# A vision tower with a state space block: convolution moved to TensorE, state sums by transposes, one more product on GpSimd

## What was changed

In passes 1 to 3 the convolution is done by TensorE: ScalarE copies the projection as it is to SBUF (`raw`), four products with diagonal matrices of the four weights (`cmm`, the matrices built once by `cdiag`) add the taps in PSUM, and the SiLU takes the bias and reads PSUM. Pass 0 keeps the old form. In passes 0 and 1 the sum over states is made by transposes with the state as the stationary operand (4 blocks of 112 columns, or 3 of 114) that add up in PSUM, turned; ScalarE copies the sum (`yt`) and TensorE turns it back (`yback`). The product u B of 4 states of 16 instead of 3 goes to GpSimd. The SiLU of the gate is written into the buffer of the gated output, so that one buffer less is held and the SiLU waits for the output products of the pass before; the normed rows have 4 slots for 7 tiles, with a wait where a slot is used again. All places in the list of steps are new (almost all of them are left out below).

```diff
@@ -50,7 +50,11 @@
 NB = N // ROWS
 XBUF, STBUF, RATES = 4, 6, 3
 UBANK, YBANK = RATES, RATES + 1
-POOLED = (3, 9, 14)
+TURNED = (0, 1)
+XSLOTS = 4
+YROWS = 114
+POOLED = (2, 6, 10, 14)
+CONVOLVED = (1, 2, 3)
 SPREAD_G = [(0, 0), (0, 1), (0, 2), (0, 3), (1, 0), (1, 1)]
...
@@ -118,7 +126,7 @@
     half = s % 2
     steps = []
     for c in range(IC):
-        steps += [(name, s, c) for name in ("inp", "tap", "conv", "silu")]
+        steps += [(name, s, c) for name in (("inpr", "raw", "cmm", "silu") if s in CONVOLVED else ("inp", "tap", "conv", "silu"))]
     steps += [("tsm", s), ("ts", s), ("save", s)]
@@ -151,7 +159,7 @@
         if s % 2 == 0:
             steps.append(("ext", i))
         steps += [("cmul", i), ("ssum", i)]
-    return steps + [("ysum", s, c), ("gated", s, c)] + [("glast", s, c)] * (s % 2)
+    return steps + [("yt", s, c), ("yback", s, c)] * (s in TURNED) + [("ysum", s, c), ("gated", s, c)] + [("glast", s, c)] * (s % 2)

...
@@ -180,49 +188,50 @@
 AT = dict(
...
-    gate1=[925, 939, 955, 962, 969, 1018],
...
-    gate2=[1362, 1381, 1428, 1440, 1444, 1466],
...
+    cdiag=[54, 113, 184],
...
+    gate1=[1029, 1039, 1050, 1067, 1052, 1080],
...
+    gate2=[1325, 1357, 1369, 1435, 1474, 1482],
...
 )
...
@@ -278,7 +287,7 @@
             elif name == "ssum":
                 s, c, n = unit(key[0])
                 if n == 0:
-                    use(("y", s, c), YBANK, [("ysum", s, c)])
+                    use(("y", s, c), YBANK, [("yt" if s in TURNED else "ysum", s, c)])
             else:
...
@@ -405,10 +414,10 @@

         SLOT = GB * (LONG + 1)
         WIDE = GB * LONG
-        SSM_WORDS = 2 * IC * WIDE + 3 * IC * WIDE + 2 * WIDE + 2 * N * WIDE + STBUF * SLOT + UNITS * GB
+        SSM_WORDS = 2 * IC * WIDE + 2 * IC * WIDE + 2 * WIDE + 2 * N * WIDE + STBUF * SLOT + UNITS * GB
         ssm_mem = sb("ssm_mem", [128, SSM_WORDS])
         cs = Carve(ssm_mem)
-        hh, sg, yg = cs(128, [2, IC, WIDE]), cs(128, [IC, WIDE]), cs(128, [IC, WIDE])
+        hh, yg = cs(128, [2, IC, WIDE]), cs(128, [IC, WIDE])
         us = cs(128, [WIDE])
...
@@ -457,6 +468,12 @@

             n = LEN[s % 2] + 1
             return ap[:, 0:GB * n].rearrange("p (b t) -> p b t", t=n)
+
+        def y_blocks(s):
+
+            if s % 2 == 0:
+                return [(1 + b * (LEN[0] + 1), LEN[0]) for b in range(GB)]
+            return [(b * (YROWS - 1), YROWS) for b in range(3)]

...
@@ -681,26 +698,52 @@
                         mm = pe.matmul(ps(name, g, p)[0:TT, (j - a) * D:(j - a + 1) * D], gT[:, hc, (j - a) * TT:(j - a + 1) * TT], wfo[:, hc, :],
                                        start=hc == 0, stop=hc == HC - 1)
                     mm.then_inc(sems[name], 1)
-                elif name in ("inp", "ginp"):
+                elif name == "ginp":

                     s, c = key
                     g, half = divmod(s, 2)
                     a, b = TILES[half]
-                    cc = c + (IC if name == "ginp" else 0)
+                    ready(name, s, c)
+                    for p in range(2 * half, 2 * half + 2):
+                        pe.wait_ge(*done("turn3", g, p))
+                    for e in range(2):
+                        mm = pe.matmul(ps(name, s, c)[:, 0:width(s)], winp[:, e, I + c * 128:I + (c + 1) * 128], xT[0:DH, e, a * TT:b * TT], start=e == 0, stop=e == 1)
+                    mm.then_inc(sems[name], 1)
+                elif name in ("inp", "inpr"):
+
+                    s, c = key
+                    g, half = divmod(s, 2)
+                    a, b = TILES[half]
                     ready(name, s, c)
                     if s == c == 0:
                         pe.wait_ge(begun[3], W_MIXER)
                     for p in range(2 * half, 2 * half + 2):
                         pe.wait_ge(*done("turn3", g, p))
                     to = ps(name, s, c)[:, 0:width(s)].rearrange("p (b j t) -> p b j t", b=GB, t=TC)
-                    if name == "inp" and half:
+                    if half:
                         wide = ps(name, s, c)[:, 0:width(s) + GB * HALO].rearrange("p (b t) -> p b t", b=GB)
                         to = wide[:, :, HALO:].rearrange("p b (j t) -> p b j t", t=TC)
                     for e in range(2):
-                        mm = pe.matmul(to, winp[:, e, cc * 128:(cc + 1) * 128], tile_columns(e, a, b), start=e == 0, stop=e == 1)
-                    if name == "inp" and half:
+                        mm = pe.matmul(to, winp[:, e, c * 128:(c + 1) * 128], tile_columns(e, a, b), start=e == 0, stop=e == 1)
+                    if half:
                         for e in range(2):
-                            mm = pe.matmul(wide[:, :, 0:HALO], winp[:, e, cc * 128:(cc + 1) * 128], tile_columns(e, a - 1, a)[:, :, 0, TC - HALO:], start=e == 0, stop=e == 1)
+                            mm = pe.matmul(wide[:, :, 0:HALO], winp[:, e, c * 128:(c + 1) * 128], tile_columns(e, a - 1, a)[:, :, 0, TC - HALO:], start=e == 0, stop=e == 1)
+                    mm.then_inc(sems[name], 1)
+                elif name == "cmm":
+
+                    s, c = key
+                    ready(name, s, c)
+                    pe.wait_ge(*done("raw", s, c))
+                    if s == CONVOLVED[0]:
+                        pe.wait_ge(*done("cdiag", c))
+                    to, n = images(ps(name, s, c), s), LEN[s % 2]
+                    for m in range(K - 1, -1, -1):
+                        if s % 2:
+                            past = hh[:, 1, c, 0:width(s) + GB * HALO].rearrange("p (b t) -> p b t", b=GB)[:, :, m:m + n]
+                            mm = pe.matmul(to, cdiag[:, c, m, :], past, start=m == K - 1, stop=m == 0)
+                        else:
+                            past = images(hh[:, 0, c, :], s)[:, :, 0:n - HALO + m]
+                            mm = pe.matmul(to[:, :, HALO - m:], cdiag[:, c, m, :], past, start=m == K - 1, stop=m == 0)
                     mm.then_inc(sems[name], 1)
@@ -731,7 +774,21 @@
                     if n == 0:
                         ready("y", s, c)
                     pe.wait_ge(*done("cmul", i))
+                    if s in TURNED:
+                        for q, (at, rows) in enumerate(y_blocks(s)):
+                            mm = pe.matmul(bank[0:rows, YBANK, q * 128:(q + 1) * 128], st[:, i % STBUF, at:at + rows], ident[:],
+                                           start=n == q == 0, stop=n == N - 1 and q == len(y_blocks(s)) - 1, is_transpose=True)
+                        mm.then_inc(sems[name], 1)
+                        continue
                     pe.matmul(images(bank[:, YBANK, :], s), ident[:], carried(st[:, i % STBUF, :], s)[:, :, 1:], start=n == 0, stop=n == N - 1).then_inc(sems[name], 1)
+                elif name == "yback":
+
+                    s, c = key
+                    ready(name, s, c)
+                    pe.wait_ge(*done("yt", s, c))
+                    for q, (at, rows) in enumerate(y_blocks(s)):
+                        mm = pe.transpose(ps(name, s, c)[:, at:at + rows], yT[0:rows, q * 128:(q + 1) * 128], ident[0:rows, 0:rows])
+                    mm.then_inc(sems[name], 1)
                 elif name == "op":
...
@@ -867,8 +924,10 @@
                 elif name in ("norm1", "norm2", "norm3"):
                     g, p = key
                     act.wait_ge(*done(f"coef{name[4]}", g, p))
+                    if name == "norm1" and (g or p >= 2):
+                        act.wait_ge(*(done("tr3", g, p - 2) if p >= 2 else done("tr3", g - 1, p + 2)))
                     for j in range(*PAIRS[p]):
-                        ins = act.activation(xln[:, j, :], h[:, g, j, :], ACT.Identity, scale=one(RSTD, j), bias=one(SHIFT, j))
+                        ins = act.activation(xln[:, j % XSLOTS, :], h[:, g, j, :], ACT.Identity, scale=one(RSTD, j), bias=one(SHIFT, j))
                     ins.then_inc(sems[name], 1)
@@ -889,6 +948,26 @@
                     src = ps("inp", s, c)
                     now = src[:, 0:width(s) + GB * HALO].rearrange("p (b t) -> p b t", b=GB)[:, :, HALO:] if s % 2 else images(src, s)
                     act.activation(images(hh[:, s % 2, c, :], s), now, ACT.Identity, scale=cw[:, c, K - 1:K], bias=cvec[:, 0, c:c + 1]).then_inc(sems[name], 1)
+                elif name == "cdiag":
+
+                    c, = key
+                    if c == 0:
+                        act.wait_ge(begun[3], W_MIXER)
+                    for m in range(K):
+                        ins = act.activation(cdiag[:, c, m, :], ident[:], ACT.Copy, scale=cw[:, c, m:m + 1])
+                    ins.then_inc(sems[name], 1)
+                elif name == "raw":
+
+                    s, c = key
+                    act.wait_ge(*done("inpr", s, c))
+                    if s >= 2:
+                        act.wait_ge(*done("gated", s - 2, c))
+                    n = width(s) + GB * HALO * (s % 2)
+                    act.activation(hh[:, s % 2, c, 0:n], ps("inpr", s, c)[:, 0:n], ACT.Copy).then_inc(sems[name], 1)
```

(59 more changed lines are left out.)

92 lines of the change are left out of this document (44 added, 48 removed).

## The computation

```python
def _L1_attn_ref(input_states, in_proj_w, conv_w, conv_b, x_proj_w, dt_proj_w, dt_proj_b, A_log, D, out_proj_w, alpha, feature_gating):
    I, N = A_log.shape                      # 384 channels, 16 states
    proj = jnp.einsum('bsd,ed->bse', input_states, in_proj_w)
    hidden, gate = jnp.split(proj.transpose(0, 2, 1), 2, axis=1)
    h = jax.lax.conv_general_dilated(hidden, conv_w, window_strides=(1,), padding=[(K - 1, 0)], dimension_numbers=('NCH', 'OIH', 'NCH'), feature_group_count=I)   # K = 4
    h = silu(h + conv_b[None, :, None])
    ssm_p = jnp.einsum('bis,ei->bse', h, x_proj_w)
    ts, Bm, Cm = jnp.split(ssm_p, [R, R + N], axis=-1)
    dt = jax.nn.softplus(jnp.einsum('bsr,ir->bsi', ts, dt_proj_w) + dt_proj_b).transpose(0, 2, 1)
    dt = dt.at[:, :, -1].multiply(alpha[None, :])
    A = -jnp.exp(A_log.astype(jnp.float32))
    dA = jnp.exp(A[None, :, None, :] * dt[:, :, :, None])
    dBu = dt[:, :, :, None] * Bm[:, None, :, :] * h[:, :, :, None]
    def step(state, xs):
        dA_t, dBu_t, C_t = xs
        state = dA_t * state + dBu_t
        return state, jnp.einsum('bin,bn->bi', state, C_t)
    ...
    y = (y + h * D[None, :, None]) * silu(gate)
    y = y.at[:, :, -1].multiply(feature_gating[None, :])
    return jnp.einsum('bis,di->bsd', y, out_proj_w)

h = _L0_tok_ref(x, L0_tok_W)                              # x: 64 images, 196 tokens of 768 values, width 192
h = h + _L0_attn_ref(_layernorm(h, axis=-1), ...)         # fast-weight attention
h = h + _L0_ffn_ref(_layernorm(h, axis=-1), ...)          # GELU feed-forward, 192 to 768 to 192
h = h + _L1_attn_ref(_layernorm(h, axis=-1), ...)         # the state space block above
h = h + _L1_ffn_ref(_layernorm(h, axis=-1), ...)          # quantized feed-forward
return h
```

## Where the time went without the edit

| | before |
|---|---|
| time, median of 3 runs | 474.05 us (473.46 to 475.83) |
| the profiled execution | 475.66 us |
| span of the slowest core in it | 473.8 us |
| PE busy | 419.6 us (89%) |
| DVE busy | 381.0 us (80%) |
| ACT busy | 358.1 us (76%) |
| POOL busy | 307.1 us (65%) |

### One profiled run, no edit

How to read it: one execution, slowest core, us unless ns; L and a number is a source line. 1 busy time by engine, 2 the same in 40 slices (tenths; PEclk the granted TensorE clock), 3 DMA queues, 4 the chain that set the end, 5 groups by cost and what they waited for, 6 DMA issues and landing times. The chain is left out here.

```text
span 473.8 us, 6948 instructions; the slowest of 8 cores (461.7 to 473.8 us)
## 1 busy us (share of the span) xinstructions
PE 419.6 (89%) x1961; PEld 297.8 (63%) x1961; DVE 381.0 (80%) x739; ACT 358.1 (76%) x797; POOL 307.1 (65%) x422
## 2 busy tenths in 40 slices
PE   2699999999999999999999999989788967668875
PEld 2598999986657677668857776744333535334544
DVE  0205536136599999999999999999998999999986
ACT  0124614456999979899898999898899899978775
POOL 0000004211598897899967889978788898988853
PEclk9859999999999999999999999999997998979956
DMA  7992103000690000790000690000057100000002
GB/s 223 233 220 85 31 2 116 1 1 0 212 368 29 1 0 1 191 310 0 0 2 5 215 386 22 2 0 1 1 158 254 58 2 0 1 1 1 15 1 89
DMA packets 17976, 38.39 MB, mean 81 GB/s; under 512 B 3617, under 2 KB 13505, under 8 KB 17842
## 3 DMA queue, kind: packets, MB, share of 16 engines
q1 hardware_dynamic: 16210, 37.73, 25.7%
q10 hardware_dynamic: 1728, 0.21, 0.5%
HBM read 36.53 MB, written 1.40 MB: 80 GB/s over the span
## 5 line engine op out<-in xcount | busy, mean ns | idle before, releaser
L1344 POOL TENSOR_TENSOR ssm_mem<-ssm_mem 128x448 f32<-128x448 f32 (+1 forms) x192 | 179.0, 947 | 26.7 <-ACT ssm_mem L952 17.5
L1177 DVE TENSOR_TENSOR_SCAN ssm_mem<-bank,ssm_mem 128x452 f32<-128x452 f32 (+1 forms) x192 | 180.6, 964 | 3.3 <-ACT bank L939 2.5
L734 PE MATMUL bank<-ssm_mem,ident 128*128 128x448 f32 (+1 forms) x384 | 157.3, 525 | 19.5 <-POOL ssm_mem L1344 14.0
L939 ACT ACTIVATE bank<-ssm_mem,amat 128x448 f32<-128x448 f32 (+1 forms) x192 | 109.0, 579 | 9.1 <-DVE ssm_mem L1177 7.6
L734 PEld LDWEIGHTS bank<-ssm_mem,ident 128*128 128x128 f32 x384 | 67.8, 195 | 73.7 <-POOL ssm_mem L1344 42.7
L1165 DVE TENSOR_TENSOR ssm_mem<-bank,ssm_mem 128x448 f32<-128x448 f32 (+1 forms) x156 | 82.5, 547 | 6.5 <-ACT bank L946 3.2
L1291 POOL TENSOR_TENSOR small<-small,nhalf 112x2 f32<-112x2 f32 (+1 forms) x24 | 17.1, 711 | 58.9 <-ACT small L866 58.9
L1333 POOL TENSOR_TENSOR ssm_mem<-ssm_mem 128x448 f32<-128x448 f32 (+1 forms) x36 | 36.6, 1017 | 11.9 <-PE bank L734 6.9
L939 ACT ACT_TABLE_LOAD x33 | 42.3, 1283 | 0.8 <-DVE bank L1154 0.2
L700 PE MATMUL bank<-xT,winp 96*128 96x448 f32 (+1 forms) x96 | 35.4, 497 | 1.3 <-issue 1.3
L671 PEld LDWEIGHTS bank<-xT,wfi 96*128 96x128 f32 x192 | 33.1, 190 | 4.8 <-issue 1.9
(11 more groups left out here) (160 smaller groups left out, 705.8 us busy)
## 6 DMA issues: line engine op xcount, KB each, us to landing
ssm_mem<-rows_scratch SPq DMA_DIRECT2D x15, 896.0 KB, 11.3
ssm_mem<-rows_scratch SPq DMA_DIRECT2D x16, 672.0 KB, 7.3
front_mem<-in_xt SPq DMA_DIRECT2D x6, 672.0 KB, 12.0
out_tiles<-h SPq DMA_DIRECT2D x6, 168.0 KB, 2.1
ssm_mem<-in_q_in SPq DMA_DIRECT2D x1, 768.0 KB, 15.9
front_mem<-in_xt SPq DMA_DIRECT2D x2, 336.0 KB, 3.6
ssm_mem<-in_x0t SPq DMA_DIRECT2D x1, 588.0 KB, 4.8
wtok<-in_w_tok SPq DMA_DIRECT2D x1, 576.0 KB, 6.0
```

What stands on the lines that cost most here:

```text
L734: pe.matmul(images(bank[:, YBANK, :], s), ident[:], carried(st[:, i % STBUF, :], s)[:, :, 1:], start=n == 0, stop=n == N - 1).then_inc(sem ...
L939: act.activation(carried(ps(name, i), s)[:, :, 1:], images(dt[:, c, :], s), ACT.Exp, scale=amat[:, c, n:n + 1]).then_inc(sems[name], 1)
L1177: dve.tensor_tensor_scan(st[:, i % STBUF, 0:n], bank[:, i % RATES, 0:n], st[:, i % STBUF, 0:n], 0.0, ALU.mult, ALU.add).then_inc(sems[name ...
L1344: pool.tensor_tensor(part, part, images(bc[:, 1, n, :], s), ALU.mult).then_inc(sems[name], 1)
```

## Measured

The kernel now needs 1.1% less time.

| | before | after |
|---|---|---|
| time, median of 6 runs each, on the same chip | 474.58 us (472.67 to 477.89) | 468.91 us (466.12 to 471.32) |
| ratio | | 0.9892, 95% interval 0.9851 to 0.9934 |
| the profiled execution | 475.66 us | 471.32 us |
| span of the slowest core in it | 473.8 us | 469.4 us |

The kernel became 1.1% faster, about 5 us. The page of the kernel after, its slowest core: busy times, and the parts of the 40 slices that answer to those of before.

A forecast was written before the change was run, and what follows sets the result against it. VectorE was taken to bound the scans, then TensorE at 247 us; with remaining waits the stretch takes about 251 us instead of 260, front and tail unchanged, so 474 - 9 = 465 us, range 456 to 474.

The forecast's parts named there:

- VectorE bounds the scans: Scans, 140 to 400 us: VectorE, busy 254 of 260 us, bounds the stretch; PE at 240, ACT 236 and POOL 222 cap relief.
- VectorE loses 23 us: Scans: three quarters of the shifted taps, about 16.5 us, and 12 products u B, 6.6 us, leave VectorE, which falls to 231.
- TensorE ends 7 us up and becomes the longest at 247 us: Scans: transposes save TensorE 24 us, diagonal products add 28 and turning back 3, making it the longest engine at 247 us.
- The turned sums: State sums of passes 0 and 1: four transposes replacing 0.92 us and three replacing 0.72 save TensorE 24 us.
- The diagonal products: Convolution of passes 1 to 3 on TensorE: 24 products of 336 and 12 of 448 columns add 28 us.
- Turning back: Turned state sums of passes 0 and 1: turning them back adds 3 us to TensorE.
- the remaining waits cost as little as before: Scan stretch: with the waits that remain it takes about 251 us instead of 260, with TensorE longest at 247.
- the front stays as it is: Before 140 us: the front, like the tail after 400 us, keeps its length.
- The way to the other side: State sums: transposes don't overlap, cost 0.26 us each; TensorE rises over 30 us, kernel about 485 us; slower had chance 0.08.
- A rival that fell: Row loads, from a follow-up forecast: their waits are what is left of the expected gain; without them 455 to 462 us.

## Review

### Why the prediction was right in its direction and high in its size

The prediction was 465 us, 9 us less. The direction, and VectorE as an engine whose load counts, held; 5 us came, with an interval of 3.1 to 7.1 us.

**The main cause.** The change takes work from VectorE, which was nearly full in the scans, and it comes in an order of steps (and with shared buffers) that suits the moved work but leaves VectorE idle for longer. As medians of the eight cores, VectorE's work in the four passes fell by 15.6 us (305.6 to 290.0), its idle time there rose by 12.9 (7.2 to 20.1), and the passes got 3.0 us shorter; the scans also started 2 us sooner. Each move carries a part of the gain: putting the convolution back on VectorE, all else as changed, cost 13 us (ratio to before 1.0165 in place of 0.9892); putting the state sums back as products cost 17 us (1.0246); three products on GpSimd in place of four cost 5.5 us (1.0010). All three undone left the new order alone, at 1.0521, 25 us over the kernel before, with VectorE idle for 27.8 us in place of 7.2. So the moves of work are worth 30 us in the new order, and the new order with its buffers takes 25 of them back. It can't be left out either: the sums and the products moved in the old order, with the convolution left on VectorE, took 1.0604, and the same work in the new order 1.0165.

**That VectorE bounds the scans: right for half of them before the change, and for one pass after it.** It was busy for 254 of 260 us, but a mean over the passes hides that TensorE was as full in passes 0 and 1: in core 2 it was busy for 83.7 of 86.3 and 68.2 of 68.7 us, VectorE for 81.2 and 67.8. VectorE alone was full in passes 2 and 3. After, the four engines lie within 8 us of each other in the slowest core from 140 to 400 us of time (TensorE 242.0, VectorE 238.5, ScalarE 235.3, GpSimd 234.1), and in pass 0 of core 2 the fullest has 80.0 of 84.4 us. Only pass 3 is still VectorE's (70.7 of 71.8 us), and there its work fell by no more than 0.5 us.

**That VectorE loses 23 us: too high.** Its busy time fell by 16.8 us in the slowest cores (381.0 to 364.2) and by 16.3 in core 2's passes. With each moment of VectorE counted once, the taps fell by 15.5 us (16.5 forecast) and the products by 4.1 (6.6 forecast), as the 547 ns of a record overlap those beside it; the scans, which nobody touched, took 1.6 us more.

**That TensorE ends 7 us up and becomes the longest at 247 us: this step failed.** It was busy for 242.0 us in the stretch of 260, 1.5 up. Three terms made the step. The turned sums were to save 24 us and saved 26: one of four transposes took 0.54 us (estimate 0.64) and one of three 0.43 (estimate 0.49), but the products that they replaced were cheaper too, 0.87 and 0.65 us at a granted clock of 1.00, where the estimate took the means of 0.92 and 0.72 over passes of which the later ran at a lower clock. The diagonal products, priced like state sums at 28 us, took 14.6 + 9.4 = 24.0. Turning back took its 3 us. Together that is 1 us more, not 7. The fall of TensorE's whole busy time by 5 us in the slowest cores isn't the moves' alone: in core 2 the sums of passes 2 and 3, which stayed as they were, took 81.9 us in place of 86.6, at a granted clock of 0.98 and 0.95 in these passes in place of 0.94 and 0.86. That TensorE is what would bind next was right: with the sums put back as products it was busy for 89.7 of 90.6 us and 76.8 of 77.1 us in passes 0 and 1 of core 2, and VectorE's waits for sums grew from 7.7 to 20.2 us.

**That the remaining waits cost as little as before (251 us for 247 of work): this step failed too, and it is the larger miss.** The sum took the fullest engine's work plus 4 us. VectorE, which had been idle for 7.2 us in the four passes, was idle for 20.1, and no other engine was full in passes 0 and 2. A unit goes through ScalarE, VectorE, ScalarE or GpSimd, GpSimd and TensorE, with six state buffers and three PSUM banks, and every engine works off one list in order. How full the engines are doesn't settle what is lost in waits: before the change, in pass 1 of core 2, TensorE, VectorE, ScalarE and GpSimd were busy for 99, 99, 93 and 85% of the time (68.2, 67.8, 64.0 and 58.2 of 68.7 us) and VectorE was idle for 0.9 us. The runs that show how much such waits weigh leave the work alone or move little of it: the old work in the new order was 25 us over the old work in the old one. Sums by transposes alone, put into the old order, made it 16 us slower (1.0327), though TensorE had 10 us less to do in the passes; four products on GpSimd alone, at other states than the three before, 17 us (1.0355), though VectorE had 2 us less.

**What was luck.** The two misses had opposite signs. With TensorE at the 242 us that it measured, the same sum (fullest engine plus 4 us) would have given 246 us for the stretch and 460 for the kernel, further from 469 than the 465 that was forecast.

**That the front stays as it is: off by 2 us, in favour.** The first scan starts at 115.4 us in place of 117.4 (medians of eight cores). With the old work in the new order it started at 114.5 (median of eight), so the order or the buffers made it, not the moves of work. The time behind the last scan kept its length: 35.6 and 36.2 us in core 2.

**The way to the other side didn't come.** It was that transposes with the state as stationary operand would not overlap and take 0.26 us each. A record lasts 275 ns, but 192 of them kept TensorE busy for 25.8 us, 0.13 us each. The Trainium skill, "TensorE: Matmul & The Clock Gate", Part 4: PE-mode transpose, gives about 275 ns for a transpose inside a kernel, of which most is latency of access; the measurement that it names is of bf16, and the transposes here are f32. The trace agrees with the 275 ns of a record, and shows beside it that one after another they cost half of that.

**A rival that fell.** VectorE waited for the loads that spread B and C, 7.7 us in the slowest core and 0 in the fastest. Without the loads of passes 1 to 3 (later passes then used the rows of pass 0) the time was 467.36 us, ratio 0.9884, the same as the changed kernel's.

**What stays open.** Whether the new order with the old work loses its 25 us by places in the list or by the waits of the shared buffers wasn't tried, and so what makes VectorE idle for longer in the changed kernel isn't shown beyond that it comes with these two. Which places of the old order don't fit the moved work is known for one: with the turned sums alone in the old order, TensorE waited 7.4 us in core 2 for ScalarE's copies of them; in the longest of these waits it stood from 152.0 to 155.3 us, its granted clock was 0.50 from 154.0 to 160.8, and VectorE was busy for 2.7 us of that time. There the wait came first and the clock behind it. Whether four products at the old states and one more would have cost the same 17 us wasn't tried, nor the convolution on TensorE alone in the old order. With the convolution back on VectorE the granted clock was lower too (0.94, 0.91 and 0.93 in passes 0 to 2 of core 2, in place of 0.98, 1.00 and 0.98); VectorE's idle time didn't grow, but how much of the 13 us is the clock's isn't separated.

### What to carry to other kernels

Price an order of steps apart from the work that it carries. Here 15.6 us less work for VectorE made the scans 3.0 us shorter, because the order that the moved work was given had VectorE idle for 20 us in place of 7. Within that order VectorE's work did count: 13.4 us put back on it made the four passes 10.1 us longer. A forecast by the fullest engine's work plus the old idle time leaves that out. Where engines walk through one fixed list, the list is part of the cost: moving work without remaking the list made this kernel 3 to 6% slower, in one place because an engine stood still for a copy that another came to late in its own list.

Read which engine is full pass by pass, and take the price of an operation from the passes that the change touches: a mean over passes hid that TensorE was as full as VectorE in two of four, and made a state sum 0.92 us where it was 0.87, and 0.72 where it was 0.65.

And moves of work can carry each other: with the convolution on TensorE and the sums as products, TensorE was the full engine in passes 0 and 1, and the transposes, at 0.54 us for 0.87, made the room.

### What the runs showed of the hardware

A sum over states made by f32 transposes that add up in PSUM costs 0.54 us for 448 columns in four pieces against 0.87 us as an f32 product with the identity, at a granted clock of 1.00 for the product: each transpose is one record, each product two. The transposes, of 112 rows and 128 columns of output each, come 0.13 us apart though a record lasts 275 ns.

The 96 records of the sums of 336 columns took 31.2 us in pass 1 before, at a granted clock of 1.00, and 37.6 us in pass 3, at 0.93; those of 448 columns 41.6 us at 1.00 in pass 0 and 46.9 us at 0.96 in pass 2 (slowest core).

TensorE's granted clock was 1.00 in passes 0 and 1 of core 2 before, and in the run with the sums put back as products. In the slowest core after the change it was 0.91 from 200 to 220 and from 260 to 280 us, where TensorE was busy for 16.8 and 16.2 of 20 us, and 1.00 from 180 to 200 us, where it was busy throughout. With turned sums and the convolution on VectorE it was 0.94 and 0.91 in passes 0 and 1 of core 2, at 77.5 of 89.4 and 64.0 of 73.1 us of busy time; with turned sums in the old order 0.94 and 0.98. There it was 1.00 from 142 to 152 us, with 9.7 us of busy time, and 0.50 from 154.0 to 160.8 us, behind a stop that began at 152.0; a group of 12 products took 2.2 us in the first stretch and 3.6 from 158.0 on. In these rows TensorE had been idle before or during each fall; no run here holds the idle time fixed and changes only the kind of product, so the part of the transposes in it isn't shown.
